# Attention maxima at two per step, and a slot table read in pieces of 1024 columns

## The chip, the cores and the metric

The kernel runs on one core of a Trainium2 chip. The metric is the device time of one execution in microseconds (us), the median of several runs. Engines are named as in the profile: PE is TensorE (PEld its weight loads), DVE is VectorE, ACT is ScalarE, POOL is GpSimd, SP is SyncE.

## The reference

Two layers over `x` of 4 images, 128 channels, 64 x 64 positions, all in float32. Layer 0 is a group norm, a dense attention with 4 heads of 32 channels over the 4096 positions of each image, and an output projection with a residual. Layer 1 treats the 16384 positions as tokens: a block attention over 32 neighbours with a mask and biases taken from an edge list of 4194304 edges, and a mixture of 8 experts. The change touches layer 0 and the part of the edge work that runs beside it.

```python
x_norm = _group_norm(x, norm_w, norm_b)
qkv = einsum('oc,bchw->bohw', qkv_w, x_norm) + qkv_b
attn = softmax(einsum('bhid,bhjd->bhij', q, k) * scale, axis=-1)
out  = einsum('bhij,bhjd->bhid', attn, v)
out  = einsum('oc,bchw->bohw', proj_w, out) + proj_b
return x + out
```

## The kernel before, in words

Layer 0 works in 32 turns (`TURNS`), numbered 0 to 31, eight for each image. A turn takes one block of 512 queries of one image through all 4096 keys in 64 steps (`STEPS`): a step is 128 keys and two of the four heads. In each step PE makes the scores of 2 heads by 512 queries (tile `S`, two buffers; `tile4`, line 86, splits a product into four matmuls that run side by side), and ACT takes Exp of them into `probs` (line 241). Every second step the weights of one group of 128 keys are complete for all heads, and PE adds them up: `weighted_sums` multiplies them with the values (line 298) and `weight_sums` with ones (line 306), four matmuls each, into the two halves of tile `O`. At the end of a turn ACT copies `O` out (`take_sums`, line 233), DVE takes reciprocals of the second half in four pieces at steps 8, 10, 12 and 14 (line 391) and multiplies at step 20 (line 399), and PE projects at step 30.

The softmax needs the maximum of each query over all keys ahead of the turn. For this PE makes, during the turn before, the scores a second time in the other orientation (128 `max` items a turn, each 128 queries of a head against 512 keys, 4 matmuls into tile `M`, line 86), and DVE reduces each to one column (line 363). A `row` item then reduces the 128 columns (line 355), transposes them by a matmul (line 271), scales them (line 365), and SP writes them with a DMA into the query stack as a 97th row (line 451), for which PE waits at step 0 of the turn (`mrow_in`).

All products that DVE evacuates go through tile `M`, which has two banks (`BANKS`): item n uses bank n % 2, and PE waits until DVE has taken item n - 2 (`m_taken`). Items come from a plan that `plan_all` writes for every turn and step: `max` items, the `row`, `proj`, and `q`, `k` and `v` blocks of 512 positions (query, key and value projections). PE, DVE and SP all follow this order. In the plan before, a turn's maxima come at 9 in 4 steps from step 0 until all 128 are done (step 56); the row is in step 60. Each `q` block is made two turns ahead in step 36. The key and value blocks of the next image are made in the last two turns of each image: blocks 0 and 1 in turns 6, 14 and 22 (steps 10, 12, 18, 20), blocks i = 2 to 7 in turns 7, 15 and 23 (`k` in step 8(i - 1) - 1, `v` in step 8(i - 1) + 4). In these last turns (`late`) the maxima, which need the new keys, come later and slower: 16 in 7 steps from step 3. A `q` or `k` block leaves `M` by two DVE operations (lines 384 and 386) into a stage buffer, from which SP copies it with twelve DMAs (`spread`, line 446) into the stack; PE waits for these (`wait_landed`) before the first maximum that needs a block. The input of a block is normalised by ACT (`normalise_xn`, line 208), up to five steps ahead, into one of two buffers.

Within a step PE does: the scores, the first item of the step, and in odd steps the weighted sums, the second item and the weight sums of an earlier group; then the items that are left:

```python
if hp == 1 and step > 1:
    weighted_sums((step - 3) // 2)
    if todo:
        item(*todo.pop(0))
    weight_sums((step - 3) // 2)
for n, what in todo:
    item(n, what)
```

Beside the attention runs work on the edge list. In turns 0 to 7 and 16 to 31 POOL issues scattered and gathered DMAs. In turns 8 to 15 `TableMaxima` reads a table of 64 MB: POOL loads pieces of 128 x 512 (4 slots of 128, `TS`) into four buffers (line 834), two of which lie in the tile `list`, and DVE reduces each piece, one every two steps after the step's items (line 844).

Of the kernel before, what the change touches and what calls it, by code (L numbers as in the profile page):

```python
# [17 lines left out]
F32 = mybir.dt.float32  # L18
# [8 lines left out]
B = 4  # L27
N = 4096
HEADS = 4
# [60 lines left out]
class Attention:  # L90
# [5 lines left out]
    STEPS = KT * 2  # L96
    BANKS = 2
    TURNS = B * NCH
    XN, STAGES, QS = 2, 2, 3
    SPREAD = 3 * HEADS * 16  # L100

    def __init__(self, nc, ctx, t):
        def sem(name):
            return ctx.enter_context(nc.semaphore("a0_" + name))

        self.nc, self.t = nc, t
        self.xn_ready = sem("xn_ready")
        self.s_ready, self.p_ready = sem("s_ready"), sem("p_ready")
        self.o_added, self.o_out, self.o_taken = sem("o_added"), sem("o_out"), sem("o_taken")
        self.m_ready, self.m_taken = sem("m_ready"), sem("m_taken")  # L110
        self.mx_final, self.mrow_out, self.mrow_in = sem("mx_final"), sem("mrow_out"), sem("mrow_in")
        self.recip_own, self.high_own = sem("recip_own"), sem("high_own")
        self.split = sem("split")
        self.landed = [sem(f"landed_{j}") for j in range(self.STAGES)]
        self.plan_all()

    def plan_all(self):

        self.index = {}
        self.uses, self.xn_uses = [], []
        self.plan = []
        first = [[("k", 0), ("v", 0), ("q", 0), ("k", 1), ("v", 1), ("q", 1)]]
        for b in range(1, NCH + 1):
            first.append([("max", 0, (b - 1) * 16 + n) for n in range(16)])
            if b + 1 < NCH:
                first.append([("k", b + 1), ("v", b + 1)])
        first.append([("row", 0)])  # L130
        self.number([sum(first, [])])
        for g in range(self.TURNS):
            steps = [[] for _ in range(self.STEPS)]
            b, c = g // NCH, g % NCH
            late = c == NCH - 1 and b + 1 < B
            if g + 1 < self.TURNS:
                n = 0
                for s in range(self.STEPS):
                    upto = 16 * max(0, s - 2) // 7 if late else (s + 1) * 9 // 4
                    while n < min(upto, 128):  # L140
                        steps[s].append(("max", g + 1, n))
                        n += 1
                assert n == 128
                steps[60].append(("row", g + 1))
            if g > 0:
                steps[30].append(("proj", g - 1))
            if g + 2 < self.TURNS:
                steps[36].append(("q", g + 2))
            if c == NCH - 2 and b + 1 < B:
                for i in range(2):  # L150
                    steps[10 + 8 * i].append(("k", (b + 1) * NCH + i))
                    steps[12 + 8 * i].append(("v", (b + 1) * NCH + i))
            if late:
                for i in range(2, NCH):
                    steps[8 * (i - 1) - 1].append(("k", (b + 1) * NCH + i))
                    steps[8 * (i - 1) + 4].append(("v", (b + 1) * NCH + i))
            self.number(steps)
        self.number([[("proj", self.TURNS - 1)]])
# [62 lines left out]
    def scalar(self, act, turns, start, end):  # L221
        t = self.t
        if start:
            self.done_xn = 0
            while self.done_xn < self.xn_before(0, 0):
                self.normalise_xn(act, self.done_xn)
                self.done_xn += 1

        def take_sums(g):
            act.wait_ge(self.o_added, (g + 1) * KT)  # L230
            if g > 0:
                act.wait_ge(self.o_taken, g)
            act.activation(t["os"][:, :, :], t["O"][:, :, :], ACT.Identity).then_inc(self.o_out, 1)  # L233

        for g in turns:
            for s in range(self.STEPS):
                act.wait_ge(self.s_ready, g * self.STEPS + s + 1)
                back = g * self.STEPS + s - PROBS
                if back >= 0:
                    act.wait_ge(self.o_added, back // 2 + 1)  # L240
                act.activation(t["probs"][:, (g * self.STEPS + s) % PROBS, :], t["S"][:, s % 2, :], ACT.Exp, scale=SCALE) \  # L241
                   .then_inc(self.p_ready, 1)
                if s == 1 and g > 0:
                    take_sums(g - 1)
                while self.done_xn < self.xn_before(g + 1, min(s + 5, self.STEPS - 1)):
                    self.normalise_xn(act, self.done_xn)
                    self.done_xn += 1
        if end:
            take_sums(self.TURNS - 1)

    def tensor(self, pe, turns, start, end):
        t = self.t
# [35 lines left out]
        def weighted_sums(kt_all):  # L288

            g, kt = kt_all // KT, kt_all % KT  # L290
            block = g // NCH * NCH + kt // QT
            if kt == 0 and g > 0:
                pe.wait_ge(self.o_out, g)
            if kt % QT == 0 and g % NCH == 0:
                pe.wait_ge(self.m_taken, self.index["v", block] + 1)
            pe.wait_ge(self.p_ready, kt_all * 2 + 2)
            for h in range(HEADS):
                pe.matmul(O[h * D:(h + 1) * D, 0, :], v[:, self.key_block(block) * QT + kt % QT, h * D:(h + 1) * D],  # L298
                          probs[:, (kt_all * 2 + h // 2) % PROBS, h % 2 * CH:(h % 2 + 1) * CH],
                          start=(kt == 0), stop=(kt == KT - 1))  # L300

        def weight_sums(kt_all):

            kt = kt_all % KT
            for h in range(HEADS):
                last = pe.matmul(O[h * D:(h + 1) * D, 1, :], t["ones"][:, :],  # L306
                                 probs[:, (kt_all * 2 + h // 2) % PROBS, h % 2 * CH:(h % 2 + 1) * CH],
                                 start=(kt == 0), stop=(kt == KT - 1))
            last.then_inc(self.o_added, 1)
# [4 lines left out]
        for g in turns:  # L314
            for s in range(self.STEPS):
# [11 lines left out]
                todo = list(self.plan[g + 1][s])  # L327
                if todo:
                    item(*todo.pop(0))
                if hp == 1 and step > 1:  # L330
                    weighted_sums((step - 3) // 2)
                    if todo:
                        item(*todo.pop(0))
                    weight_sums((step - 3) // 2)
                for n, what in todo:
                    item(n, what)
        if end:
# [7 lines left out]
    def vector(self, dve, turns, start, end, beside=None):  # L345
# [3 lines left out]
        def item(n, what):  # L349
            kind, block = what[0], what[1]  # L350
            bank = self.bank(n)
            if kind == "row":

                dve.wait_ge(self.m_taken, n)
                dve.reduce_max(t["mx"][:, :], t["mx8"][:, :, :], AX.X).then_inc(self.mx_final, 1)
                if block > 0:
                    dve.wait_ge(self.mrow_in, block * 16)
            dve.wait_ge(self.m_ready, n + 1)
            if kind == "max":
                kc, row = what[2] // 16, what[2] % 16  # L360
                if what[2] == 0 and block > 0:
                    dve.wait_ge(self.mx_final, block)
                dve.reduce_max(t["mx8"][:, row, kc:kc + 1], bank, AX.X).then_inc(self.m_taken, 1)  # L363
            if kind == "row":
                dve.tensor_scalar(t["mrow"][:, :], bank[0:HEADS * QT, 0:128], -1.0 / MROW, None, ALU.mult) \
                   .then_inc(self.m_taken, 1)
# [20 lines left out]

        def reciprocals(n, g):
            if n == 0:
                dve.wait_ge(self.o_out, g + 1)  # L390
            last = dve.reciprocal(t["os"][:, 1, n * W:(n + 1) * W], t["os"][:, 1, n * W:(n + 1) * W])  # L391
            if n == self.RECIPS - 1:
                last.then_inc(self.recip_own, 1)
# [415 lines left out]
class TableMaxima:  # L809

    TS, BUFS = 4, 4
    PIECES = SLOTS // 128 // TS
    EACH = PIECES // NCH

    def __init__(self, nc, ctx, t, table):
        assert not (self.EACH % self.BUFS or self.PIECES % NCH)
        self.t, self.table = t, table
        self.loaded = [ctx.enter_context(nc.semaphore(f"slots_loaded_{k}")) for k in range(self.BUFS)]  # L820
        self.reduced = ctx.enter_context(nc.semaphore("slots_reduced"))

        W, own = self.TS * 128, ctx.enter_context(nc.sbuf_tensor("slots", [128, 2, self.TS * 128], F32))
        self.piece = [t["list"][:, k * W:(k + 1) * W] for k in range(2)] + [own[:, k, :] for k in range(2)]

    def pool(self, pool):
        W = self.TS * 128
# [721 lines left out]
def build(nc, a, out, dbg=None):  # L1549
    with ExitStack() as whole:  # L1550
        def sb(name, shape, dt=F32, ctx=whole):
            return ctx.enter_context(nc.sbuf_tensor(name, shape, dt))
# [21 lines left out]
        with ExitStack() as l0:  # L1574
# [7 lines left out]
                "xn": sb("x_norm", [128, Attention.XN, CH], F32, l0),  # L1582
                "o_t": sb("o_t", [128, CH], F32, l0),
                "os": sb("o_sums", [128, 2, CH], F32, l0),
                "mx8": sb("mx8", [128, HEADS * QT, NCH], F32, l0),
                "mx": sb("mx", [128, HEADS * QT], F32, l0),
                "mrow": sb("mrow", [HEADS * QT, 128], F16, l0),
                "wqk": sb("w_qk", [128, 2 * C], F32, l0),
# [86 lines left out]
```

## Time and profile before

| what | value |
|---|---|
| median of 3 runs | 5759.35 us (5758.21 to 5768.15) |
| the profiled execution, its own time | 5765.72 us |
| its span | 5763.9 us |
| mean granted clock of PE | 0.97 |
| first Exp of turn 0, last Exp of turn 31 | 584.0 us, 4724.1 us after the span's start |

The profile is of one execution. The attention stage lies between the last two numbers; ahead of it are the edge lists and the norm, behind it layer 1, neither of which the change touches except for the first maxima. In the rows of stretches the columns after the length are the busy times of PE, PEld, DVE, ACT and POOL, the granted clock, the DMA share and GB/s. In the rows below, the number after "x" is a count of instructions, "[... <-DVE mx L363]" is idle time of an engine before the row's instruction and what ended it, and a tile's name stands as `output<-inputs`. Matmuls are pipelined, and the end of a group of matmuls is modelled; the time for which a group holds PE is read from its start to the start of the next group.

### The profile page before, as it was taken

Reading aid. Unit: us, or ns where it says so; the run is one execution under the profiler, and the core shown is the slowest. Engines: PE = TensorE matmul, PEld = TensorE weight load, DVE = VectorE, ACT = ScalarE, POOL = GpSimd, SP = SyncE. Lnnn points to the kernel's source line nnn. Section 1 sums busy time; section 2 is a strip of 40 time slices with the busy share of each in tenths; the row PEclk is TensorE's granted clock in tenths of the full one; section 3 lists DMA queues with packets and bytes.
Section 4 is the critical chain, followed back from the end, with each engine's and each line's share of the span. In section 5 each row is a group of like instructions: output and inputs, shape, how many; then the busy total and the mean of one; then the engine's idle time right before and its main releaser. Section 6 shows DMA issues by size and latency. Waiting matters only on the chain. (4 is left out here: it accounts for less than half of the span.)

```text
span 5763.9 us, 142150 instructions
## 1 busy us (share of the span) xinstructions
PE 4820.0 (84%) x59202; PEld 1864.7 (32%) x59202; DVE 4318.3 (75%) x8855; ACT 2423.0 (42%) x2691; POOL 1816.3 (32%) x2236
## 2 busy tenths in 40 slices
PE   0006999999889998888999999899999988998888
PEld 0001333333333333332333333333333335664433
DVE  8997677777678778877777777667777717887898
ACT  0000555555444454444555555455555554552111
POOL 0006666666211111111666666666630000000000
PEclk9996999999999999999999999999999998888999
DMA  9901000000022222222000000000000000000000
GB/s 364 388 8 28 5 5 5 5 8 10 18 58 67 69 68 66 67 72 62 5 5 5 7 6 10 21 5 5 5 8 4 4 14 1 0 0 10 16 16 17
DMA packets 139309, 221.73 MB, mean 38 GB/s; under 512 B 82984, under 2 KB 109360, under 8 KB 130096
## 3 DMA queue, kind: packets, MB, share of 16 engines
q0 software_dynamic: 73872, 68.61, 4.7%
q1 hardware_dynamic: 59024, 78.09, 4.4%
q10 hardware_dynamic: 5904, 67.44, 2.8%
q8 instruction: 417, 6.83, 0.5%
q14 instruction: 92, 0.75, 0.0%
HBM read 111.79 MB, written 76.87 MB: 33 GB/s over the span
## 5 line engine op out<-in xcount | busy, mean ns | idle before, releaser
L363 DVE TENSOR_REDUCE mx<-M 128x1 f32<-128x512 f32 x4096 | 2649.8, 685 | 913.3 <-PE M L86 888.7
L241 ACT ACTIVATE probs<-S 128x1024 f32<-128x1024 f32 x2048 | 2037.9, 1022 | 2031.9 <-PE S L86 2013.0
L86 PE MATMUL M<-k_stack,q_stack 96*32 96x512 f16 x16384 | 1560.8, 389 | 267.5 <-DVE mx L363 123.7
L86 PE MATMUL S<-q_stack,k_stack 97*32 97x512 f16 x16384 | 1250.8, 380 | 13.7 <-PEq L1606 5.7
L298 PE MATMUL O<-probs,v 128*32 128x512 f32 x8192 | 1077.6, 594 | 0.5 <-ACT o_sums L233 0.3
L955 POOL DMA_INDIRECT gval<-in_edge_values,gidx x1024 | 969.4, 947 | 342.9 <-issue 342.9
L306 PE MATMUL O<-probs,ones 128*32 128x512 f32 x8192 | 1075.6, 593 | 0.0
L86 PEld LDWEIGHTS M<-k_stack,q_stack 96*32 96x32 f16 x16384 | 433.8, 94 | 1477.9 <-DVE mx L363 1084.7
L86 PEld LDWEIGHTS S<-q_stack,k_stack 97*32 97x32 f16 x16384 | 463.1, 97 | 763.5 <-issue 515.9
L789 POOL DMA_INDIRECT slot_table<-ev,idx x640 | 622.9, 973 | 239.8 <-issue 239.8
L306 PEld LDWEIGHTS O<-probs,ones 128*32 128x32 f32 x8192 | 264.1, 110 | 437.6 <-issue 327.4
L588 PE MATMUL M<-mv,gmat 128*128 128x8 f32 x2 | 0.6, 356 | 445.2 <-DVE mv L565 445.2
L298 PEld LDWEIGHTS O<-probs,v 128*32 128x32 f32 x8192 | 264.8, 110 | 113.4 <-ACT o_sums L233 2.5
L1411 PE MATMUL S<-expert_w,ln_xh 128*128 128x512 f32 x512 | 262.4, 637 | 43.0 <-DVE moe_acc L1532 40.4
L834 POOL DMA_DIRECT2D list<-slot_table x128 | 68.7, 537 | 580.1 <-DVE t_edge L844 449.3
L1532 DVE SCALAR_TENSOR_TENSOR moe_acc<-S,moe_gates,moe_acc 128x128 f32<-128x128 f32 x896 | 236.9, 340 | 0.1
L834 POOL DMA_DIRECT2D slots<-slot_table x128 | 68.7, 536 | 494.6 <-DVE t_edge L844 493.4
L1036 ACT ACTIVATE ln_sq<-ln_xc 128x512 f32<-128x512 f32 x64 | 40.3, 630 | 375.7 <-DVE ln_xc L1031 375.7
L530 ACT ACT_TABLE_LOAD x1 | 1.3, 1283 | 428.3 <-issue 428.3
L391 DVE RECIPROCAL o_sums<-o_sums 128x128 f32<-128x128 f32 x128 | 119.8, 940 | 53.7 <-ACT o_sums L233 53.7
L1101 POOL MEMSET diag<- 128x32 f32 x1 | 0.1, 123 | 469.7 <-POOLq L1608 469.7
L1411 PEld LDWEIGHTS S<-expert_w,ln_xh 128*128 128x128 f32 x512 | 90.2, 196 | 169.3 <-DVE moe_acc L1532 95.9
(180 smaller groups left out, 3225.3 us busy)
## 6 DMA issues: line engine op xcount, KB each, us to landing
slot_table<-edge_zero ACTq DMA_DIRECT2D x32, 2048.0 KB, 15.8
edge_rc<-in_edges SPq DMA_DIRECT2D x32, 1024.0 KB, 11.8
list<-slot_table POOLq DMA_DIRECT2D x128, 256.0 KB, 3.3
slots<-slot_table POOLq DMA_DIRECT2D x128, 256.0 KB, 3.3
gval<-in_edge_values,gidx POOLq DMA_INDIRECT x1024
k_stack<-stage SPq DMA_DIRECT2D x384, 32.0 KB
q_stack<-stage SPq DMA_DIRECT2D x384, 32.0 KB
slot_table<-ev,idx POOLq DMA_INDIRECT x640
```

The costliest lines, as they stand in the source:

```text
L86: last = pe.matmul(out[r:r + D, :], stationary[:, r:r + D], moving, **flags)
L241: act.activation(t["probs"][:, (g * self.STEPS + s) % PROBS, :], t["S"][:, s % 2, :], ACT.Exp, scale=SCALE) \
L298: pe.matmul(O[h * D:(h + 1) * D, 0, :], v[:, self.key_block(block) * QT + kt % QT, h * D:(h + 1) * D], probs[:, (kt_all * 2 + h // 2) % PR ...
L306: last = pe.matmul(O[h * D:(h + 1) * D, 1, :], t["ones"][:, :], probs[:, (kt_all * 2 + h // 2) % PROBS, h % 2 * CH:(h % 2 + 1) * CH], star ...
L363: dve.reduce_max(t["mx8"][:, row, kc:kc + 1], bank, AX.X).then_inc(self.m_taken, 1)
L391: last = dve.reciprocal(t["os"][:, 1, n * W:(n + 1) * W], t["os"][:, 1, n * W:(n + 1) * W])
L789: pool.indirect_dma_start(flat, bass.IndirectOffsetOnAxis(ap=idx8[:, k:k + 1], axis=0), ev8[:, k:k + 1], None, bounds_check=NOWHERE - 1, o ...
L834: pool.dma_start(self.piece[k], tab[:, bass.ds(r * (self.BUFS * W) + k * W, W)]).then_inc(self.loaded[k], 16)
L955: pool.indirect_dma_start(t["gval"][:, k:k + 1], None, flat, bass.IndirectOffsetOnAxis(ap=t["gidx"][:, k:k + 1], axis=0)) \
L1036: act.activation(self.sq[:, :], self.xc[:, p, :], ACT.Square).then_inc(self.squared, 1)
L1411: last = pe.matmul(ebk[:, k, m * CH:(m + 1) * CH], xh[:, (2 * kp + k) * 128:(2 * kp + k + 1) * 128], t["ew"][:, 4 * m:4 * m + 4, :].rearra ...
L1532: last = dve.scalar_tensor_tensor(acc[:, 1 - p, tile, :], src, gx, acc[:, 1 - p, tile, :], ALU.mult, ALU.add)
```

## The change

The plan gives each step exactly two maxima. They run five steps (`AHEAD`) earlier than the step's number in the turn: step s carries maxima 2(s + 5) and 2(s + 5) + 1 of the next turn, and steps 59 to 63 the first ten of the turn after it. The first ten of turn 1 are done ahead of step 0 of turn 0. The row follows the last maximum, in step 58. Because maxima of two turns overlap with the row, `mx8` gets two buffers. The slower pace in the last turn of an image goes; the steps of `k`, `v`, `q` and `proj` stay.

In PE's order, even steps now have the weighted sums of the group before between their two maxima, odd steps the weight sums. So the weighted sums wait for the Exp of the step just before. The copy of `O` splits in two halves with a semaphore each (`take_sums` after the Exp of step 1, `take_weights` after that of step 2). The normalised input gets a third buffer and is made three steps ahead instead of five. A table piece has 8 slots (1024 columns): 16 pieces a turn in place of 32, one every four steps, still in four buffers.

```diff
-    XN, STAGES, QS = 2, 2, 3
+    XN, STAGES, QS = 3, 2, 3
+    AHEAD = 5
...
+        first.append([("max", 1, n) for n in range(2 * self.AHEAD)])
...
-            late = c == NCH - 1 and b + 1 < B
-            if g + 1 < self.TURNS:
-                n = 0
-                for s in range(self.STEPS):
-                    upto = 16 * max(0, s - 2) // 7 if late else (s + 1) * 9 // 4
-                    while n < min(upto, 128):
-                        steps[s].append(("max", g + 1, n))
-                        n += 1
-                assert n == 128
-                steps[60].append(("row", g + 1))
+            for s in range(self.STEPS):
+                ahead = s + self.AHEAD
+                chunk = g + 1 + ahead // self.STEPS
+                if chunk < self.TURNS:
+                    n = ahead % self.STEPS * 2
+                    steps[s] += [("max", chunk, n), ("max", chunk, n + 1)]
+                    if n + 2 == 2 * self.STEPS:
+                        steps[s].append(("row", chunk))
...
         def take_sums(g):
-            act.wait_ge(self.o_added, (g + 1) * KT)
+            act.wait_ge(self.o_summed, (g + 1) * KT)
             if g > 0:
                 act.wait_ge(self.o_taken, g)
-            act.activation(t["os"][:, :, :], t["O"][:, :, :], ACT.Identity).then_inc(self.o_out, 1)
+            act.activation(t["os"][:, 0, :], t["O"][:, 0, :], ACT.Identity).then_inc(self.o_out, 1)
+
+        def take_weights(g):
+            act.wait_ge(self.o_added, (g + 1) * KT)
+            act.activation(t["os"][:, 1, :], t["O"][:, 1, :], ACT.Identity).then_inc(self.o_out, 1)
...
+                if s == 2 and g > 0:
+                    take_weights(g - 1)
-                while self.done_xn < self.xn_before(g + 1, min(s + 5, self.STEPS - 1)):
+                while self.done_xn < self.xn_before(g + 1, min(s + 3, self.STEPS - 1)):
...
+                if hp == 0 and step > 0:
+                    weighted_sums(step // 2 - 1)
                 if hp == 1 and step > 1:
-                    weighted_sums((step - 3) // 2)
-                    if todo:
-                        item(*todo.pop(0))
-                    weight_sums((step - 3) // 2)
+                    weight_sums(step // 2 - 1)
                 for n, what in todo:
                     item(n, what)
...
-                if what[2] == 0 and block > 0:
-                    dve.wait_ge(self.mx_final, block)
-                dve.reduce_max(t["mx8"][:, row, kc:kc + 1], bank, AX.X).then_inc(self.m_taken, 1)
+                if what[2] == 0 and block > 1:
+                    dve.wait_ge(self.mx_final, block - 1)
+                dve.reduce_max(t["mx8"][:, block % 2, row, kc:kc + 1], bank, AX.X).then_inc(self.m_taken, 1)
...
-    TS, BUFS = 4, 4
+    TS, BUFS = 8, 4
...
-        W, own = self.TS * 128, ctx.enter_context(nc.sbuf_tensor("slots", [128, 2, self.TS * 128], F32))
-        self.piece = [t["list"][:, k * W:(k + 1) * W] for k in range(2)] + [own[:, k, :] for k in range(2)]
+        W, own = self.TS * 128, ctx.enter_context(nc.sbuf_tensor("slots", [128, 3, self.TS * 128], F32))
+        self.piece = [t["list"][:, 0:W]] + [own[:, k, :] for k in range(3)]
```

## Rows read from the trace of the kernel before

**Rows 1.** The page: busy time by engine; granted clock in 40 slices

```profile
PE 4820.0 (84%) x59202; PEld 1864.7 (32%) x59202; DVE 4318.3 (75%) x8855; ACT 2423.0 (42%) x2691; POOL 1816.3 (32%) x2236
...
PEclk9996999999999999999999999999999998888999
```

**Rows 2.** Turns 17, 6, 9, 7, 15, 23, 31: length, busy by engine, PEclk, DMA

```profile
2854.40:2979.90 125.50, 118.89 (x1558) 40.84 (x1554) 89.05 (x138) 65.26 (x66) 81.20 (x94) 1.00 0.04 5
1333.40:1464.90 131.50, 122.86 (x1642) 43.51 (x1638) 93.27 (x144) 66.91 (x69) 80.53 (x101) 1.00 0.06 11
1752.40:1886.00 133.60, 120.47 (x1559) 40.74 (x1554) 107.10 (x170) 65.27 (x66) 17.18 (x32) 1.00 0.24 67
1464.90:1618.30 153.40, 133.95 (x1795) 49.12 (x1791) 102.16 (x156) 69.54 (x72) 20.86 (x25) 0.98 0.09 20
2560.00:2726.50 166.50, 135.63 (x1795) 48.95 (x1791) 121.32 (x189) 69.65 (x72) 14.68 (x28) 0.98 0.23 66
3613.50:3765.00 151.50, 132.30 (x1802) 49.02 (x1798) 102.11 (x156) 69.57 (x73) 95.87 (x113) 0.99 0.09 20
4641.70:4724.00 82.30, 82.00 (x1013) 32.77 (x1009) 4.83 (x6) 61.97 (x64) 0.00 (x0) 1.00 0.01 2
```

**Rows 3.** Who waited for whom: us in total, times, longest

```profile
PEld M L86 <- DVE mx L363: 1174.6, 2197, 1.9
```

**Rows 4.** Timeline, start of turn 18: start, length, engine, instruction, idle time before

```profile
2980.15 1.89 DVE L363 TENSOR_REDUCE mx<-M 128x1 f32<-128x512 f32 x3 [5.07 <-PE M L86]
...
2981.98 0.39 PE L86 MATMUL M<-k_stack,q_stack 96*32 96x512 f16 x4
...
2982.20 1.03 PE L306 MATMUL O<-probs,ones 128*32 128x512 f32 x8
2982.43 0.69 DVE L363 TENSOR_REDUCE mx<-M 128x1 f32<-128x512 f32 x1 [0.39 <-PE M L86]
...
2983.06 0.61 PE L86 MATMUL S<-q_stack,k_stack 97*32 97x512 f16 x8
...
2987.07 0.61 PE L86 MATMUL S<-q_stack,k_stack 97*32 97x512 f16 x8
...
2987.72 1.02 ACT L241 ACTIVATE probs<-S 128x1024 f32<-128x1024 f32 x1 [1.56 <-PE S L86]
```

**Rows 5.** Timeline, a reciprocal of turn 18 and the maximum behind it

```profile
3004.24 0.94 DVE L391 RECIPROCAL o_sums<-o_sums 128x128 f32<-128x128 f32 x1
...
3005.10 0.63 DVE L363 TENSOR_REDUCE mx<-M 128x1 f32<-128x512 f32 x1
```

**Rows 6.** Timeline, the first row of maxima, ahead of turn 0

```profile
579.91 0.29 DVE L355 TENSOR_REDUCE mx<-mx 128x16 f32<-128x128 f32 x1
...
580.34 0.58 PE L271 MATMUL M<-ident,mx 128*16 128x128 f32 x2 [1.21 <-DVE mx L355]
...
581.27 0.52 SPq L451 DMA_DIRECT2D q_stack<-mrow  x1
...
582.96 1.04 PE L86 MATMUL S<-q_stack,k_stack 97*32 97x512 f16 x8 [2.03 <-DMA q_stack<-mrow]
```

**Rows 7.** Timeline, a key block in turn 23: scores behind it, evacuation, transfers

```profile
3627.83 0.61 PE L86 MATMUL S<-q_stack,k_stack 97*32 97x512 f16 x8
...
3628.08 0.75 DVE L384 TENSOR_SCALAR stage<-M,qk_bias 128x512 f16<-128x512 f32 x1 [1.05 <-PE M L86]
...
3629.64 8.25 SPq L446 DMA_DIRECT2D k_stack<-stage  x12
```

**Rows 8.** By line: a table piece's reduction; the page's DMA issues: its transfer

```profile
L844 DVE TENSOR_REDUCE t_edge<-list 128x4 f32<-128x512 f32 x128 | 85.9, 675 | 1.5 <-DMA list<-slot_table 1.5
...
list<-slot_table POOLq DMA_DIRECT2D x128, 256.0 KB, 3.3
```

**Rows 9.** Same view, around a key block of turn 15 (PEclk third from last)

```profile
2574.90:2578.30 3.40, 1.22 (x20) 0.37 (x20) 3.36 (x6) 2.05 (x2) 0.54 (x1) 0.99 0.08 19
2578.30:2581.70 3.40, 3.40 (x24) 0.93 (x20) 1.75 (x3) 0.00 (x0) 0.00 (x0) 0.50 0.49 125
```

More of the change, by code:

```diff
@@ L108, in __init__ @@
         self.s_ready, self.p_ready = sem("s_ready"), sem("p_ready")
-        self.o_added, self.o_out, self.o_taken = sem("o_added"), sem("o_out"), sem("o_taken")
+        self.o_summed, self.o_added = sem("o_summed"), sem("o_added")
+        self.o_out, self.o_taken = sem("o_out"), sem("o_taken")
         self.m_ready, self.m_taken = sem("m_ready"), sem("m_taken")
@@ L152, in plan_all @@
                     steps[12 + 8 * i].append(("v", (b + 1) * NCH + i))
-            if late:
+            if c == NCH - 1 and b + 1 < B:
                 for i in range(2, NCH):
@@ L249, in scalar @@
             take_sums(self.TURNS - 1)
+            take_weights(self.TURNS - 1)
     def tensor(self, pe, turns, start, end):
@@ L292, in weighted_sums @@
             if kt == 0 and g > 0:
-                pe.wait_ge(self.o_out, g)
+                pe.wait_ge(self.o_out, 2 * g - 1)
             if kt % QT == 0 and g % NCH == 0:
@@ L297, in weighted_sums @@
             for h in range(HEADS):
-                pe.matmul(O[h * D:(h + 1) * D, 0, :], v[:, self.key_block(block) * QT + kt % QT, h * D:(h + 1) * D],
+                last = pe.matmul(O[h * D:(h + 1) * D, 0, :], v[:, self.key_block(block) * QT + kt % QT, h * D:(h + 1) * D],
                           probs[:, (kt_all * 2 + h // 2) % PROBS, h % 2 * CH:(h % 2 + 1) * CH],
                           start=(kt == 0), stop=(kt == KT - 1))
+            last.then_inc(self.o_summed, 1)
         def weight_sums(kt_all):
-            kt = kt_all % KT
+            g, kt = kt_all // KT, kt_all % KT
+            if kt == 0 and g > 0:
+                pe.wait_ge(self.o_out, 2 * g)
             for h in range(HEADS):
@@ L354, in item @@
                 dve.wait_ge(self.m_taken, n)
-                dve.reduce_max(t["mx"][:, :], t["mx8"][:, :, :], AX.X).then_inc(self.mx_final, 1)
+                dve.reduce_max(t["mx"][:, :], t["mx8"][:, block % 2, :, :], AX.X).then_inc(self.mx_final, 1)
                 if block > 0:
@@ L389, in reciprocals @@
             if n == 0:
-                dve.wait_ge(self.o_out, g + 1)
+                dve.wait_ge(self.o_out, 2 * g + 2)
             last = dve.reciprocal(t["os"][:, 1, n * W:(n + 1) * W], t["os"][:, 1, n * W:(n + 1) * W])
@@ L1584, in build @@
                 "os": sb("o_sums", [128, 2, CH], F32, l0),
-                "mx8": sb("mx8", [128, HEADS * QT, NCH], F32, l0),
+                "mx8": sb("mx8", [128, 2, HEADS * QT, NCH], F32, l0),
                 "mx": sb("mx", [128, HEADS * QT], F32, l0),
```

## The prediction

> **What bounds the kernel now.** I read the page's busy shares first [rows 1]: no engine fills the span, and TensorE's granted clock is full in nearly all slices of the attention stage, so time there is either matmul time or waiting. Then the busy time by stretch, cut at the first Exp of a turn [rows 2]. The reader is to see three kinds of turn. A plain turn takes 125.5 us. Turn 31, which has no maxima, takes 82.3 us for its 64 steps, 1.29 us a step. The turns that make keys for the next image (7, 15, 23) take 151.5 to 166.5 us, and those with the slot table (8 to 14, of which 14 also makes two key blocks) 133.6. The summed waits [rows 3] name what is lost: TensorE's weight load for maxima waits for VectorE 2197 times. Last the timeline of one plain stretch [rows 4]: a maximum's product holds TensorE for 0.22 us (2981.98 to 2982.20), four weighted sums 0.86 (to 2983.06), so the scores take 1.29 - 0.86 = 0.43. The 128 maxima should add 28 us to turn 31's 82.3, giving 110.7; the plain turn takes 15 us more. VectorE takes 0.69 us for a lone maximum and 0.60 for each in a row (three in 1.89), about three times what a product takes TensorE, and there are two banks: where maxima follow one another TensorE waits for a bank, and during the long sums VectorE idles. **TensorE bounds the turn, with waits that the order of the work makes.**
>
> **The even rate.** A step becomes scores, maximum, four sums, maximum: 0.43 + 0.22 + 0.86 + 0.22 = 1.73 us, 110.7 a turn. VectorE needs 1.2 of these. It starts 0.45 us after a product is issued and ends 0.69 later, at 1.14 [rows 4]; the bank is wanted a step after the issue, at 1.73, so with a few hundredths for the semaphore VectorE may be 0.55 late. The Exp, now needed one step later instead of two, starts 0.65 us after its scores begin and takes 1.02 [rows 4]; its sums start at 1.73 + 0.65 = 2.38, so 0.7 us are spare for ScalarE's rarer work. The second buffer of maxima and the new semaphores add no instruction that an engine is busy with.
>
> What else TensorE pays in a plain turn: VectorE is free 0.04 us before the next maximum is ready, so a service operation of length d delays TensorE by about d - 0.59; the bounds are 0 and d. A reciprocal takes 0.86 of VectorE's queue [rows 5]: 0.27, four times, 1.1. The normalisation of a turn's output, shorter than that, costs nothing. The output projection is 0.86 of matmul, and that time covers its evacuation. A query block is 0.86, and its two evacuations end 0.25 + 1.56 after it [rows 7] where the bank is wanted after 1.51: 0.35 more, 1.2. Splitting the copy of the sums adds a ScalarE instruction on an engine busy 65 of 125 us [rows 2]; I take 0.2 for the first sums of a turn waiting for its first half.
>
> The row of maxima moves: today it comes three steps after the last maximum, now right behind it in step 58, ahead of all later products in TensorE's queue. It must wait for the maximum (0.23 + 0.69) and for VectorE's last reduction until the row's matmul, 0.43 (579.91 to 580.34) [rows 6]: 1.4 us with its own. Its transfer then has five steps, against the 1.2 us between the issue's end and the scores that it released [rows 6]. Sum: 110.7 + 1.1 + 0.86 + 1.2 + 0.2 + 1.4 = 115.5, a gain of 10.0 in 17 plain turns; I take as much for turns 0 and 30: -190. Turns 6 and 22 add two key and two value blocks, 4 x 0.86 + 2 x 0.35: 119.6 against 131.5 [rows 2], -24 for both. The ten maxima done ahead of step 0 cost about 10 x 0.69 less the 2 us in which TensorE waits for the first row [rows 6], +4.5.
>
> **Keys for the next image.** This works against the change. The old plan slowed the maxima in turns 7, 15 and 23 so that they reach a key block well after it is made. The new one does not: key block i (2 to 7) is still made at the end of step 8i-9, and its first maximum is now in step 8i-5. TensorE gets there after three steps, 5.2, the scores, 0.43, and the evacuation's 0.35: 6.0 us after the product's end. The block is there later [rows 7]: product end 3627.83, evacuation from 3628.08, then twelve transfers whose issues fill SyncE's queue from 3629.64 for 8.25 us, to 3637.89, 10.1 us after the product; with the 1.2 of rows 6 the last lands at 11.2 (a microsecond later for i = 6, where the query block of step 36 still holds SyncE's queue). (A transfer on GpSimd's queue took 3.3 from its issue [rows 8]; by that, the high end is 12.7.) TensorE stands 5.2 us, with the step's maxima, sums and all scores queued behind, and VectorE and ScalarE run dry. Six in a turn: 31.5.
>
> The clock makes it worse. In a stretch of 3.4 us in which TensorE was busy for 1.22 the granted clock was 0.99, and in the next 3.4 us it was 0.50, 1.2 GHz [rows 9]. A fall loses 1.7 us if TensorE has work throughout. A 5.2 us wait can bring two, partly over idle time: 1 to 3.4 us, I take 2, 12 a turn. The Trainium skill (TensorE: Matmul & The Clock Gate, "Loop structure matters more than you think") warns that a wait for a transfer between bursts of matmuls drops the clock to half; its example is a wait of 8 us. If only waits of that length counted, the sum would be 36 us lower (rival E); rows 9 show a fall after less, so the measurement decides.
>
> Such a turn: 115.5 + 12 x 0.86 + 6 x 0.35 + 31.5 + 12 = 171.4 against 153.4 (turn 7) and 151.5 (turn 23) [rows 2]: **slower by 18 and 20.** Three buffers for normalised input and a lookahead of three keep ScalarE from waiting there; that cost is in the old turns.
>
> **The slot table.** VectorE's 32 reductions a turn of 512 columns (0.675 each [rows 8]) become 16 of 1024. With 0.29 for 128 columns [rows 6] the slope is 1.0 ns a column: 1.19 us, 1.35 at most (twice). That saves VectorE 2.6 us a turn, but a piece is lumpier: 1.11 of queue time, 0.52 for TensorE, 8.3 in 16. Three places where a reciprocal or the normalisation follows a piece with no idle time between cost 1.7 more. Turns 8 to 14: 125.5 against 133.6, -57 for seven (turn 14's key blocks left out on both sides). The transfers, 512 KB every four steps on four buffers, have four pieces' time against 3.3 us for half the size [rows 8]; hidden. Turn 15 has both troubles: 171.4 + six landings later by 1.4 beside the table's transfers (8.4) + ten pieces that no wait hides (5.2) + 5 that its end costs today over turn 7's (13.1 more, of which 8.1 are the table's) = 190 against 166.5, +24.
>
> **Sum:** -190 - 24 - 57 + 38 + 24 + 4.5 = -204.5. The durations are of an execution that took 5765.7 us (span 5763.9), 0.1% over the median of 5759.35; off the median that is **5555 us**.
>
> **The rivals.**
> (A) The key blocks arrive in time, and no landing wait or clock fall appears: the three turns lose 43.5 each and turn 15 its 8.4 too, 5555 - 139 = 5416. It needs twelve transfers within 6 us; rows 7 show 8.25 for their issue alone. 0.08.
> (B) Slower: two banks give no slack. Then each service operation costs TensorE its full length instead of d - 0.59: per turn 4 x 0.59, 0.7 each for normalisation and projection (a 512-column operation takes 0.69 to 0.75, rows 4 and 7), 1.2 for the query and 0.3 for the row, 5.3 in all, over 31 turns 164, and 16 pieces by 0.59 in eight turns 76: 5795. It decides from a VectorE delay of about 0.5 us. For it: a reciprocal today does hold up the maximum behind it by 0.86 [rows 5]. Against: 0.59 us of every step are free by rows 4. 0.04.
> (C) The wait at the row, 1.4 us, also drops the clock: 31 x 1.7 = 53, 5608. The plain turn has waits of up to 1.9 us [rows 3] at a granted 1.00 [rows 2], which speaks against; those are single, though. 0.11.
> (D) The waits only move: TensorE loses the same 15 us a turn elsewhere, 5759 less nothing. Turn 31 runs at 1.29 a step with the same sums and Exps, against it. 0.03.
> (E) Waits of 5 us for keys leave the clock at full rate: 3 x 12 less, 5519. Rows 9 speak against. 0.03.
>
> **Numbers.** My forecast has 0.71. Its unknowns: landings 5 to 6.7 us (0 to +27), the clock 1 to 3.4 (-18 to +25), pieces 0 to 0.76 (-60 to +30), the row 1.2 to 1.6, reciprocals 0 to 0.86. Together that is 5490 to 5620; reaching on to C makes 5485 to 5645, leaving out A, B and D, 0.15; E lies inside. About 0.2% (11.5 us) is what can be told from no change: faster 0.93 (forecast, A, C, E), same 0.03 (D), slower 0.04 (B).
>
> **What would show it.** Plain turns of 115 to 116 us, table turns near 125, turns 7 and 23 *longer* than before, near 171. In the waits: TensorE for the key transfers, 18 times some 5 us; for the row's reduction, 31 times over 1 us; the wait for maxima nearly gone outside the reciprocals. The clock at 0.50 behind most key waits, and 1.00 in plain turns. Pieces of 1.2 us. Wrong if plain turns stay over 120 (B or D), or the three late turns end under 150 (A).

## The result and the profile after

The changed kernel takes 5558.3 us (median of 4 runs, 5551.0 to 5567.9) against 5760.0 for the kernel before (4 runs): a ratio of 0.965, interval 0.963 to 0.967. The forecast was 5555 us, within 5485 to 5645. The whole came out as forecast; the question for the experiments is whether it did so by its own terms or by errors that cancel. Both happened, and the first part is the larger one: most terms came out within 4 us, and the larger error of turn 15 cancels theirs.

The page of the changed kernel, its busy shares and the granted clock in 40 slices:

```profile
PE 4701.2 (85%) x59202; PEld 2091.8 (38%) x59202; DVE 4374.5 (79%) x8727; ACT 2486.5 (45%) x2723; POOL 1750.7 (32%) x2108
...
PEclk9997899999899999999999999899999989888999
```

They answer to [rows 1]. The clock line now shows 8 in its slices 11 and 26, which hold most of turns 7 and 23, where it showed 9. The busy time by stretch, cut as in [rows 2] (turns 17, 9, 7, 15, 23, 31; the columns are length, busy PE, PEld, DVE, ACT, POOL, granted clock, DMA share, GB/s):

```profile
2759.40:2874.80 115.40, 113.89 (x1558) 50.64 (x1554) 91.52 (x139) 67.22 (x67) 73.80 (x86) 1.00 0.04 6
1699.20:1825.30 126.10, 116.31 (x1558) 42.01 (x1554) 106.89 (x155) 67.20 (x67) 8.46 (x16) 1.00 0.23 71
1401.00:1573.50 172.50, 139.08 (x1795) 58.60 (x1791) 104.89 (x157) 71.43 (x73) 63.70 (x78) 0.89 0.08 18
2461.60:2642.60 181.00, 140.74 (x1798) 53.29 (x1794) 123.73 (x176) 71.43 (x73) 7.07 (x14) 0.91 0.19 57
3457.00:3630.30 173.30, 137.53 (x1800) 58.05 (x1794) 104.50 (x157) 71.43 (x73) 111.63 (x131) 0.90 0.08 18
4434.70:4518.60 83.90, 83.59 (x1020) 28.19 (x1016) 4.83 (x6) 65.41 (x65) 0.00 (x0) 1.00 0.01 2
```

A plain turn fell from 125.5 to 115.4 us, a turn with the slot table from 133.6 to 126.1. The three turns that make keys for the next image grew: 153.4 to 172.5, 166.5 to 181.0, 151.5 to 173.3, at a granted clock of 0.89 to 0.91. The summed waits (engine, line waited for: us in total, times, longest) say at what:

```profile
PEld M L86 <- DVE mx L373: 749.2, 1885, 2.3
...
PE M L86 <- DMA k_stack<-stage: 82.3, 18, 7.5
...
PE M L279 <- DVE mx L365: 38.6, 32, 1.2
```

The first row is that of [rows 3], 1174.6 us before. (Such a row counts time in which a weight load stands, though the matmuls ahead of it may still run; it is larger than what TensorE loses. The prediction's sign that this wait would nearly go can therefore not be read from it: turn 17 still has 56 such waits, 18.2 us, against 66 and 32.6 us before.) The other two are new: 18 waits for key transfers, 4.6 us each on average, and a wait at each of the 32 rows of maxima. The timeline of a plain stretch, the starts of TensorE's groups:

```profile
2769.00 0.72 PE L86 MATMUL S<-q_stack,k_stack 97*32 97x512 f16 x8
...
2769.43 0.51 PE L86 MATMUL M<-k_stack,q_stack 96*32 96x512 f16 x4
...
2769.65 1.15 PE L306 MATMUL O<-probs,v 128*32 128x512 f32 x8
...
2770.51 0.51 PE L86 MATMUL M<-k_stack,q_stack 96*32 96x512 f16 x4
...
2770.73 0.72 PE L86 MATMUL S<-q_stack,k_stack 97*32 97x512 f16 x8
```

Scores, maximum, sums, maximum, and the next scores 1.73 us after the first, with no wait between: 0.43, 0.22, 0.86, 0.22 as in [rows 4]. The end of step 58:

```profile
2862.18 0.61 PE L86 MATMUL S<-q_stack,k_stack 97*32 97x512 f16 x8
...
2863.69 0.39 PE L86 MATMUL M<-k_stack,q_stack 96*32 96x512 f16 x4
...
2864.13 0.69 DVE L373 TENSOR_REDUCE mx<-M 128x1 f32<-128x512 f32 x1 [0.39 <-issue]
2864.86 0.29 DVE L365 TENSOR_REDUCE mx<-mx 128x16 f32<-128x128 f32 x1
...
2865.29 0.27 PE L279 MATMUL M<-ident,mx 128*16 128x128 f32 x1 [1.21 <-DVE mx L365]
...
2865.30 0.40 PE L86 MATMUL S<-q_stack,k_stack 97*32 97x512 f16 x3
```

The row's product starts 1.60 us after the last maximum's, which itself takes 0.22: 1.38 us of waiting, ended by the chain that the prediction wrote out. From the scores of this step to the next ones it is 3.12 us, 1.39 more than 1.73, so the product itself adds almost nothing. A key block in turn 23, and the busy time and clock around it:

```profile
3477.37 0.60 PE L86 MATMUL S<-q_stack,k_stack 97*32 97x512 f16 x8
...
3481.94 0.62 PE L86 MATMUL M<-k_stack,q_stack 96*32 96x512 f16 x4 [3.96 <-DMA k_stack<-stage]
```

```profile
3478.00:3481.40 3.40, 0.00 (x0) 0.00 (x0) 0.55 (x1) 1.02 (x1) 2.49 (x4) 1.00 0.23 58
3481.40:3484.80 3.40, 2.86 (x20) 0.96 (x24) 0.75 (x2) 0.00 (x0) 0.89 (x2) 0.50 0.01 0
```

TensorE does nothing for 3.4 us at a granted clock of 1.00, and has 0.50 in the next 3.4. The trace has 19 such falls between turns 1 and 30, 106 us at half the full clock, all in the three key turns. Of these 17 begin during a wait for keys or within 1.3 us behind one; one follows a wait of 1.7 us for a maximum, and one a wait of 7.5 us at the end of turn 15 that no transfer ends.

### The profile page after: what moved, and what is told of

The parts are those of the page before. It is cut to its first block and busy times, and to the rows that moved or that the text cites. A ratio compares the mean times of both kernels' runs of the same rounds, so it can differ in the third digit from the quotient of the medians.

```text
span 5552.0 us, 141477 instructions
## 1 busy us (share of the span) xinstructions
PE 4701.2 (85%) x59202; PEld 2091.8 (38%) x59202; DVE 4374.5 (79%) x8727; ACT 2486.5 (45%) x2723; POOL 1750.7 (32%) x2108
## 5 line engine op out<-in xcount | busy, mean ns | idle before, releaser
L373 DVE TENSOR_REDUCE mx<-M 128x1 f32<-128x512 f32 x4096 | 2716.6, 688 | 790.1 <-PE M L86 766.4
L246 ACT ACTIVATE probs<-S 128x1024 f32<-128x1024 f32 x2048 | 2098.0, 1024 | 1837.6 <-PE S L86 1828.0
L86 PE MATMUL M<-k_stack,q_stack 96*32 96x512 f16 x16384 | 1760.9, 390 | 175.4 <-DMA k_stack<-stage 82.3
L86 PE MATMUL S<-q_stack,k_stack 97*32 97x512 f16 x16384 | 1318.2, 381 | 8.8 <-PEq L1616 7.5
L317 PE MATMUL O<-probs,ones 128*32 128x512 f32 x8192 | 1104.1, 599 | 0.0
L306 PE MATMUL O<-probs,v 128*32 128x512 f32 x8192 | 1096.2, 596 | 0.6 <-ACT o_sums L234 0.3
L86 PEld LDWEIGHTS M<-k_stack,q_stack 96*32 96x32 f16 x16384 | 512.8, 95 | 1149.9 <-DVE mx L373 673.6
L86 PEld LDWEIGHTS S<-q_stack,k_stack 97*32 97x32 f16 x16384 | 516.9, 98 | 826.9 <-issue 551.5
L317 PEld LDWEIGHTS O<-probs,ones 128*32 128x32 f32 x8192 | 285.4, 111 | 158.7 <-ACT o_sums L238 5.5
L844 POOL DMA_DIRECT2D slots<-slot_table x96 | 50.8, 529 | 732.4 <-DVE t_edge L854 722.4
```

The costliest lines, as they stand in the source:

```text
L86: last = pe.matmul(out[r:r + D, :], stationary[:, r:r + D], moving, **flags)
L306: last = pe.matmul(O[h * D:(h + 1) * D, 0, :], v[:, self.key_block(block) * QT + kt % QT, h * D:(h + 1) * D], probs[:, (kt_all * 2 + h // ...
L373: dve.reduce_max(t["mx8"][:, block % 2, row, kc:kc + 1], bank, AX.X).then_inc(self.m_taken, 1)
```

## The experiments

All compare with the kernel before on the same chip; its time differs a little between chips, so kernels are compared by their ratios to it. Each edit is on the changed kernel unless it says otherwise.

**Table pieces of 512 columns again.**

```diff
-    TS, BUFS = 8, 4
+    TS, BUFS = 4, 4
```

> The changed kernel with the table again in pieces of 512 columns (32 a turn), all else as changed. Theory (a VectorE operation of length d holds TensorE up by d - 0.59 us): a 512 piece, 0.60 us of VectorE's queue, costs nothing by itself, and about 0.6 only in the five places where a reciprocal or the normalisation follows it at once. Turns 8 to 14 fall from 126.2 to about 118.5 us, turn 15 by some 3, the whole by 57: 5501. Rival (VectorE's total work counts, and larger pieces save 2.6 us of it a turn): the table turns rise to about 129, the whole by 21: 5579.

Measured: 5507.0 us, ratio 0.956 (0.954 to 0.957), against 0.965. Turn 9:

```profile
1693.80:1813.20 119.40, 114.53 (x1562) 41.15 (x1558) 105.22 (x171) 67.18 (x68) 17.18 (x32) 1.00 0.26 76
```

The larger pieces cost the changed kernel some 54 us (0.0093 of 5760). VectorE's busy time in turn 9 is about the same with either size (105.2 us here, 106.9 with 1024), so its total is not what decides: the lumps are. With the old pieces the stretch without other service (steps 40 to 56) runs at the plain turn's 1.73 us a step; with the new ones each piece there adds 0.54 (2.27 us from scores to scores in turn 9 of the changed kernel), where the prediction had 0.52:

```profile
1779.99 0.61 PE L86 MATMUL S<-q_stack,k_stack 97*32 97x512 f16 x8
...
1782.26 0.61 PE L86 MATMUL S<-q_stack,k_stack 97*32 97x512 f16 x8
```

On top of the rest of the change the larger pieces are a loss; on the kernel before they were not run alone. Turn 15 did not fall by the 3 us expected. It takes 181.4 us against 181.0, and its six waits for keys are longer, 27.2 us in all against 20.5 with pieces of 1024:

```profile
2416.00:2597.40 181.40, 140.34 (x1798) 52.29 (x1794) 121.86 (x192) 71.35 (x73) 15.76 (x30) 0.91 0.22 62
...
PE M L86 <- DMA k_stack<-stage: 27.2, 6, 5.6
```

**Maxima two steps ahead.**

```diff
-    AHEAD = 5
+    AHEAD = 2
```

> The changed kernel with maxima two steps ahead instead of five, so that the first maximum of key block i comes seven steps after the block instead of four. Theory (TensorE waits in turns 7, 15 and 23 for the twelve key transfers, which land 11.2 us after the product, and the clock falls behind each wait): TensorE now arrives after 11.2 us, the waits shrink to 0 to 1.5 us and the clock stays at 1.00. Turns 7 and 23 fall from 173 to about 130 us, turn 15 from 181 to about 148, plain turns stay at 115.4: the whole 5435. Rival (these turns are long by the key and value products, their evacuations and ScalarE's normalising, which this leaves alone): turns 7, 15 and 23 stay over 160, the whole over 5520.

Measured: 5443.6 us, ratio 0.944 (0.942 to 0.946). Turns 7, 15 and 23, and the waits for keys in the whole kernel:

```profile
1397.40:1529.90 132.50, 126.37 (x1795) 53.66 (x1791) 104.09 (x157) 71.44 (x73) 61.00 (x75) 1.00 0.11 23
2419.10:2571.90 152.80, 128.51 (x1798) 49.41 (x1794) 122.28 (x175) 71.39 (x73) 7.06 (x14) 0.98 0.23 68
3387.40:3518.00 130.60, 125.84 (x1798) 53.84 (x1792) 104.04 (x157) 71.42 (x73) 83.72 (x99) 1.00 0.10 23
...
PE M L86 <- DMA k_stack<-stage: 3.1, 4, 1.0
```

One constant takes 40 us from turn 7, 28 from turn 15 and 43 from turn 23, 18 waits become 4 short ones, and the granted clock is back at 1.00, 0.98 and 1.00. The same products, evacuations and normalisations are done, so the long turns were long by when the keys are wanted. Turn 15 keeps more than expected (152.8 against 148).

**Both sums in the odd steps again.**

```diff
-                if hp == 0 and step > 0:
-                    weighted_sums(step // 2 - 1)
                 if hp == 1 and step > 1:
+                    weighted_sums(step // 2 - 1)
+                    if todo:
+                        item(*todo.pop(0))
                     weight_sums(step // 2 - 1)
```

> The changed kernel with the maxima at the even rate, but both groups of sums again in the odd steps (scores, maximum, sums, maximum, sums; even steps scores, maximum, maximum). Theory (what counts is that 0.86 us of sums part two maxima, so that a bank is free when it is wanted): in the odd step the first maximum waits 0.32 us for its bank, 3.78 us a pair of steps instead of 3.46, so plain turns rise from 115.4 to about 125.5, table turns by about 8, the whole to about 5830, slower than the kernel before. Rival (the lower and even rate of 2 in place of 2.25 a step is what helps): plain turns stay within 2 us of 115.4, the whole within 5540 to 5620.

Measured: 5852.1 us, ratio 1.015 (1.013 to 1.017): slower than the kernel before, with the same even rate. Turn 17, and an odd step in it:

```profile
2905.80:3031.60 125.80, 118.58 (x1558) 41.30 (x1554) 89.25 (x138) 64.13 (x67) 81.48 (x94) 1.00 0.04 5
```

```profile
2940.12 0.60 PE L86 MATMUL S<-q_stack,k_stack 97*32 97x512 f16 x8
2940.13 1.89 DVE L374 TENSOR_REDUCE mx<-M 128x1 f32<-128x512 f32 x3 [0.82 <-PE M L86]
2940.88 0.10 PEld L86 LDWEIGHTS M<-k_stack,q_stack 96*32 96x32 f16 x4 [0.65 <-DVE mx L374]
2940.88 0.40 PE L86 MATMUL M<-k_stack,q_stack 96*32 96x512 f16 x4 [0.15 <-DVE mx L374]
...
2941.10 1.03 PE L306 MATMUL O<-probs,v 128*32 128x512 f32 x8
```

The two maxima of the even step go into both banks one behind the other; the scores of the odd step take 0.43 us, to 2940.55, and its first maximum starts at 2940.88, when VectorE has emptied a bank: 0.33 us lost, where 0.32 was expected. So of the change's 10 us a plain turn, all are lost when only the order of the sums goes back. The three key turns, which keep the five steps ahead and take 187 to 190 us here, are then the reason why it ends behind the kernel before.

**The old pace with the new order of the sums.** The plan of the kernel before (its loop over `upto`, row in step 60, the slower pace in the last turn of an image, nothing ahead of step 0), all else as changed.

```diff
-                ahead = s + self.AHEAD
...
+                    upto = 16 * max(0, s - 2) // 7 if late else (s + 1) * 9 // 4
...
+                steps[60].append(("row", g + 1))
```

> The changed kernel with the maxima at the old pace (9 in 4 steps from step 0, row in step 60, 16 in 7 steps in turns 7, 15 and 23), but the new order of the sums. Theory (order counts, rate little): one wait of 0.32 us in four steps, 4.5 us a turn more than the even rate, but the row no longer waits (1.65 less): plain turns about 118.3. Turns 7 and 23 have no wait for keys: about 136, turn 15 about 150. The whole about 5530. Rival (the rate is what helps): plain turns stay near 125.5, the whole 5640 or more.

Measured: 5544.9 us, ratio 0.963 (0.961 to 0.964). Turns 17 and 23:

```profile
2742.80:2861.50 118.70, 116.20 (x1558) 42.14 (x1554) 89.84 (x138) 67.16 (x67) 77.67 (x88) 1.00 0.04 6
3460.80:3601.90 141.10, 131.56 (x1801) 50.37 (x1797) 102.56 (x156) 71.28 (x74) 92.02 (x108) 0.98 0.10 22
```

The order alone brings a plain turn from 125.5 to 118.7 us. The even rate takes it on to 115.4, and gives about as much back in the three key turns: as a whole the two paces differ by 0.002, within their intervals. Turn 23 is 141.1 instead of the 136 expected, and turn 15 is 156.2 instead of 150. The expectation had no wait for keys in turn 23; there is still one, of 2.9 us, and the clock is at 0.98.

This run and the one before keep the third buffer for normalised input, its shorter lookahead and the split copy of `O`. No run took these back by themselves, so what they are worth in the key turns is not shown.

**Both gains together:** `AHEAD = 2` and `TS = 4`.

> Two edits on the changed kernel: maxima two steps ahead and table pieces of 512 columns again. Theory (key waits and table pieces are separate terms): the 115 us of the one edit and the 51 us of the other add up, less a few in turn 15 where both lie: 5395. Rival (the table turns and the key turns share VectorE, and one gain eats part of the other): 5415 or more.

Measured: 5398.2 us, ratio 0.936 (0.934 to 0.937). The two terms add: 0.029 below the changed kernel, against 0.021 and 0.009 one by one. In turn 15 they do not:

```profile
2373.20:2518.70 145.50, 128.25 (x1798) 48.30 (x1794) 120.45 (x191) 71.41 (x74) 15.74 (x30) 0.98 0.27 77
```

With two steps ahead the smaller pieces take 7.3 us off this turn (152.8 to 145.5), with five they took nothing (181.0 to 181.4).

**The row one step later,** on top of both.

```diff
-                    if n + 2 == 2 * self.STEPS:
-                        steps[s].append(("row", chunk))
+            if g + 1 < self.TURNS:
+                steps[self.STEPS - self.AHEAD].insert(1, ("row", g + 1))
...
+                if what[2] == 127 and block > 0:
+                    final(n + 1, block)
```

`final` is the wait and the reduction of line 365, which now follow the last maximum at once.

> The kernel of the run with both edits, and the row of maxima one step later: VectorE makes the last reduction right behind the last maximum in step 61, and TensorE's product of the row stands between the sums and the second maximum of step 62. Theory (the 1.65 us at the end of a plain turn is TensorE waiting for that reduction): the wait goes, 0.15 for the product stays, and at step 0 TensorE waits 0.15 to 0.5 us for the row's transfer, which now has 2.1 us: 1.0 to 1.3 us a turn less, 31 to 40 in all: 5360. Rival (the wait only moves to the row's transfer at step 0): the same time within 10 us, and a wait for the row's transfer of over 1 us a turn.

Measured: 5387.6 us (5370.4 to 5395.5), ratio 0.933 (0.931 to 0.935): the lowest median of all, but its interval overlaps that of the run without this edit, so the gain is not shown, and it lies between the theories. Turns 3, 9 and 17:

```profile
929.10:1043.40 114.30, 113.97 (x1562) 45.82 (x1558) 91.44 (x139) 67.17 (x68) 69.36 (x86) 1.00 0.04 6
1644.60:1764.70 120.10, 114.70 (x1562) 40.70 (x1558) 105.37 (x170) 67.22 (x68) 17.16 (x32) 1.00 0.25 75
2638.50:2753.70 115.20, 113.99 (x1562) 45.83 (x1558) 91.43 (x138) 67.15 (x68) 74.88 (x87) 1.00 0.04 6
```

Turn 3 gains the 1.1 us expected, turn 17 gains 0.3, turn 9 loses 0.8 against the 119.3 us of the run without this edit. The wait at step 0 tells why: TensorE's scores wait 22 times for the row's transfer, 1.0 us each, where 0.15 to 0.5 was expected. The issue by SyncE of the row that is made in turn 9 and the scores that waited for it, and the same for turn 17:

```profile
1760.77 0.52 SPq L466 DMA_DIRECT2D q_stack<-mrow  x1
...
1763.96 0.61 PE L86 MATMUL S<-q_stack,k_stack 97*32 97x512 f16 x8 [1.22 <-DMA q_stack<-mrow]
```

```profile
2750.37 0.52 SPq L466 DMA_DIRECT2D q_stack<-mrow  x1
...
2753.01 0.62 PE L86 MATMUL S<-q_stack,k_stack 97*32 97x512 f16 x8 [0.91 <-DMA q_stack<-mrow]
```

From issue to scores it is 3.19 us beside the table's transfers and 2.64 beside the gathers of turn 17; in turn 3, beside the scatters, it is 1.66 (1041.04 to 1042.70). Other turns of this run spread around these: 3.2 to 4.1 us in turns 8 to 14 (table), 1.8 to 2.8 in turns 16 to 28 (gathers), and in turns 0 to 6 (scatters) 1.7 four times and 2.6 to 3.0 three times. The theory was right on what the row's wait is, and took the transfer at one price.

**Maxima four steps ahead.**

```diff
-    AHEAD = 5
+    AHEAD = 4
```

> The changed kernel with maxima four steps ahead instead of five, all else as changed; beside the runs with five and two it gives a third point for turns 7, 15 and 23. Theory (a wait for each of 18 key blocks that shrinks by the step's 1.73 us, and falls of the clock behind it that cost some 2 us each): 18 waits of 2.8 us, 51 in all over the run with two steps, and falls of the clock still behind most, 10 to 30: 5505 to 5525, turns 7 and 23 about 153. Rival (a wait of 2.8 us leaves the clock alone and only its length counts): 5495, turns 7 and 23 at 148. Second rival (what counts is whether TensorE waits at all, and not how long): 5550 as with five.

Measured: 5511.2 us (5495.7 to 5526.3), ratio 0.956 (0.954 to 0.959). The waits for keys, and turn 7:

```profile
PE M L86 <- DMA k_stack<-stage: 57.5, 18, 5.2
```

```profile
1399.50:1563.10 163.60, 139.89 (x1799) 61.68 (x1795) 104.99 (x157) 71.42 (x74) 60.88 (x74) 0.91 0.09 19
```

18 waits of 3.2 us instead of 2.8. Against the run with two steps ahead turns 7 and 23 are longer by 31.1 and 32.4 us. Their waits for keys are 19.6 and 22.9 us, where two steps ahead leave 1.1 and 1.0, so 23 of the 63.5 us are more than the waits. With five steps these turns are longer by 40.0 and 42.7, with waits of 29.3 and 32.5 us, and again 23 us are more than the waits. So the length of the wait counts, against the second rival, and some 2 us behind each wait (23 for 12) come on top, against the first. That these are the clock's is an inference, with one number for it: the matmuls of turn 7, 1795 with five steps and with two, are busy for 139.1 and 126.4 us, those of turn 23 for 137.5 and 125.8, by the profile's modelled ends. No run kept the waits and took the clock's falls away. The three key turns together came out as the expectation's terms (61 to 81 us over two steps ahead): turn 15 is longer by 14 and the sum is 78. Turns 7 and 23 did not, 163.6 and 163.0 us where 153 was expected; turn 15 made part of it up.

## Why the prediction was right, point by point

| term | forecast | measured |
|---|---|---|
| even step | 1.73 us | 1.73 |
| plain turn | 115.5 | 115.4 |
| turns 6 and 22 | 119.6 | 120.9, 120.8 |
| turns 8 to 13 | 125.5 | 125.6 to 126.2 |
| a 1024 piece, and what it costs TensorE | 1.19, 0.52 | 1.21, 0.54 |
| four reciprocals | 1.1 | 1.0 |
| wait at the row, with its product | 1.4 | 1.4 |
| wait for a key block, turns 7 and 23 | 5.2 | 4.9, 5.4 |
| the same in turn 15 | 5.2 + 1.4 | 3.4 |
| beside the waits, turns 7 and 23 | 12 | 11.8, 11.2 |
| turns 7 and 23 | 171.4 | 172.5, 173.3 |
| turn 15 | 190 | 181.0 |
| turn 31 | 82.3 | 83.9 |
| start of turn 0 | +4.5 | +4.7 (588.7 against 584.0) |

**The even rate** did what its sum said, and the runs with one half of it undone say which half: the sums between the maxima, since a bank must be emptied while TensorE has something else to do. Without that, an even rate alone is worth nothing (125.8 us). The rule that a VectorE operation of length d costs d - 0.59 held for the pieces to 0.02 us; four reciprocals cost 1.0 us, not 1.1 (from scores to scores step 9 of turn 17 takes 2.08 us and steps 11, 13 and 15 take 1.95, against 1.73). Rivals B and D fall with this.

**The row** cost what was forecast, and plain turns stayed at a clock of 1.00: rival C did not occur.

**The key turns** 7 and 23 came out within 2 us, for the greater part by their own terms. The mechanism was right, and rivals A and E fall: 18 waits, falls of the clock behind 17 of them, gone when the maxima come seven steps after the block. With two steps ahead these turns take 132.5 and 130.6 us, 131.4 and 129.6 without the waits that are left, where the terms of the prediction leave 127.9: some 2 to 3 us were missing. The waits are 29.3 and 32.5 us where 31.5 was forecast:

```profile
PE M L86 <- DMA k_stack<-stage: 29.3, 6, 5.5
...
PE M L86 <- DMA k_stack<-stage: 32.5, 6, 7.5
```

What is then left of 172.5 and 173.3 us is 11.8 and 11.2, where 12 had been taken for the clock; that it is the clock is inferred, as said above.

In **turn 15** the term "six landings later by 1.4" failed. The waits of this turn in the changed kernel:

```profile
PE M L86 <- DMA k_stack<-stage: 20.5, 6, 4.5
```

They are shorter beside the table, not longer: the pieces slow TensorE on its way to the wait. The run with pieces of 512 shows it, where the waits grow to 27.2 us and the turn stays as long. A cost that lies ahead of a wait for something already under way is taken off that wait; I had added the two. On the other side, that turn with two steps ahead is 152.8 us, where my terms give 138, or 143 with all sixteen pieces counted. What the other 10 us are was not followed.

**The sum** is closer than its terms. Between the two profiled executions the plain turns with turns 0 and 30 changed by -192 us (forecast -190), turns 6 and 22 by -21 (-24), 8 to 14 by -54 (-57), 7 and 23 by +41 (+38), 15 by +14.5 (+24), 31 by +1.5 (nothing) and the start by +4.7 (+4.5): -205.5 against -204.5. That the two agree within 1 us is luck. Turn 15 and the plain turns came out 12 us shorter than forecast, the others together 11 us longer.

**Turn 31** was costed at nothing and lost 1.6 us. It has no maxima, so a step is 1.29 us there and the Exp, now needed one step sooner, is no longer early. The waits for an Exp in that turn, in the changed kernel and in the kernel before:

```profile
PEld O L306 <- ACT probs L246: 9.2, 29, 0.3
...
PEld S L86 <- ACT probs L241: 0.3, 1, 0.3
```

29 waits of the sums' weight loads, where the kernel before has a single one, of 0.3 us, ahead of scores; with both sums in the odd steps again turn 31 takes 82.4. The 0.7 us that the prediction found spare are those of a step of 1.73.

## What to carry to other kernels

With few buffers between two engines the order of the work inside a step matters before its rate: put the producer's long independent work between two items of the consumer, and check that any service operation of the consumer fits into the slack this leaves, since one large operation costs more than two small ones where each small one fits. A steady rate must still respect when its inputs exist: moving consumers earlier by a constant moved them in front of transfers whose issue alone took 8 us, and one constant returned more than half as much as the whole change had won. When costs lie ahead of a wait for something already on its way, they come off the wait and don't add to it.

## What the runs showed of the hardware that was not expected

The transfer of the same 4 KB row took, in one kernel, 3.2 to 4.1 us from its issue to the scores beside the table's 256 KB loads, 1.8 to 2.8 in the turns with gathers, and between 1.7 and 3.0 in those with scatters. The DMA shares of turns 3 and 17 are both 0.04, with 1.66 and 2.64 us, so the share alone does not tell it; what does was not separated.

The granted clock also fell behind short waits. With four steps ahead, waits of 3.3 us on average went with 0.91 in turn 7, about as low as the 0.89 of the changed kernel with its waits of 4.9. And in turn 15 of the changed kernel it fell where no key was waited for:

```profile
2477.90:2481.30 3.40, 1.55 (x24) 0.37 (x20) 3.40 (x5) 1.58 (x2) 0.53 (x1) 1.00 0.14 34
2481.30:2484.70 3.40, 3.40 (x28) 1.08 (x24) 1.94 (x4) 0.02 (x1) 0.00 (x0) 0.50 0.66 203
```

In the first stretch TensorE was busy for 1.55 us, and its longest wait, for a maximum, was 1.70 us.
